# First expert's gates spread by TensorE in both expert stages of a convolution and attention hybrid

### What is the reference?

```python
def _L2_ffn_ref(x, gate_w, gate_b, W1, b1, W2, b2):      # 8 experts
    probs = softmax(xf @ gate_w + gate_b)                # xf: 2048 tokens x 64
    top2_vals, top2_idx = top_k(probs, 2)
    cw = zeros((N, 8)).at[arange(N)[:, None], top2_idx].add(top2_vals)
    for each expert e:
        h = gelu(xf @ W1[e] + b1[e])                     # 2048 x 128
        acc += cw[:, e, None] * (h @ W2[e] + b2[e])

def _L3_ffn_ref(x, gate_w, gate_b, w1, w2, w3):          # 16 experts
    probs = softmax(x @ gate_w + gate_b)
    dispatch = top two of probs, divided by their sum, zero elsewhere
    for each expert e:
        hidden = silu(x @ w1[e]) * (x @ w2[e])           # 2048 x 128
        out += dispatch[:, e, None] * (hidden @ w3[e])
```

### What does the change do?

In both stages the gates of the first expert (units 0 to 3) no longer come from DRAM. For each chunk TensorE multiplies `gT` by a matrix whose first row (of the half concerned) is ones and whose others are zero, two matmuls that put the gates on all 128 partitions of PSUM bank 4 or 5, and VectorE multiplies the hidden unit by that bank. Only two such banks exist, so the spread of chunk c waits for the weighing of chunk c - 2. The rows fetched begin with expert 1, and the slots are numbered from it. In the second stage VectorE weighs units 0 to 3 (between its products) and GpSimd starts with unit 4. There bank pair 2 of the hidden products is banks 4 and 5: units 0 to 3 now alternate between pairs 0 and 1, and unit 4, the first on pair 2, waits for four weighings. GpSimd fills the new constant `first_row` at the start.

```diff
--- before.py
+++ after.py
@@ -257,6 +257,7 @@
         nsc = sb("nsc", [P, 4])
         zeros = sb("zeros", [P, HID])
         ones64 = sb("ones64", [C, P])
+        first_row = sb("first_row", [P, 2, P])
         eyedup = sb("eyedup", [C, P])
 
         gw2 = sb("gw2", [P, EXP2])
@@ -329,8 +330,21 @@
 
         def gate_slot(which, e):
 
-            so_far = sum(f % 3 == e % 3 for f in range(EXP2)) if which == 3 else 0
-            return e % 3, so_far + e // 3 + 1
+            slot = (e - 1) % 3
+            so_far = sum((f - 1) % 3 == slot for f in range(1, EXP2)) if which == 3 else 0
+            return slot, so_far + (e - 1) // 3 + 1
+
+        def spread_bank(c):
+
+            return 4 + c % 2
+
+        def pair_of(kk):
+
+            return kk % 2 if kk < CHUNKS else (kk - 2) % 3
+
+        def before_in_pair(kk):
+
+            return next((i for i in range(kk - 1, -1, -1) if pair_of(i) == pair_of(kk)), None)
 
         def attention_steps(eng, step, in_loop=None):
 
@@ -429,9 +443,9 @@
                     sp.dma_start(rows.rearrange("e (q o n) -> o e q n", o=2, n=P)[o],
                                  gT[C * o:C * o + experts]).then_inc(S("gates_stored"), 16)
                 sp.wait_ge(S("gates_stored"), 32 * (which - 1))
-                for e in range(experts):
+                for e in range(1, experts):
                     slot, _ = gate_slot(which, e)
-                    if e >= 3:
+                    if e >= 4:
                         sp.wait_ge(S(f"f{which}_hid_ready"), CHUNKS * (e - 2))
                     for half in range(2):
                         at = slice(half * TOK // 2, (half + 1) * TOK // 2)
@@ -529,6 +543,11 @@
             gp.memset(zeros[:], 0.0).then_inc(S("zeros_ready"), 1)
             gp.wait_ge(S("zeros_ready"), 1)
             gp.memset(ones64[:], 1.0).then_inc(S("ones_ready"), 1)
+            gp.memset(first_row[:], 0.0).then_inc(S("zeros_ready"), 1)
+            gp.wait_ge(S("zeros_ready"), 2)
+            for o in range(2):
+                gp.memset(first_row[C * o:C * o + 1, o, :], 1.0).then_inc(S("ones_ready"), 1)
+                gp.wait_ge(S("ones_ready"), o + 2)
             gp.memset(b2two[:], 0.0).then_inc(S("b2_zeroed"), 1)
             gp.memset(gates[:], 0.0).then_inc(S("gates_zeroed"), 1)
 
@@ -549,7 +568,8 @@
             l3_pool(gp)
             ln_pool(gp, 3)
 
-            for kk in range(CHUNKS * EXP3):
+            gp.wait_ge(S("f3_hid_ready"), CHUNKS)
+            for kk in range(CHUNKS, CHUNKS * EXP3):
                 e, c = kk // CHUNKS, kk % CHUNKS
                 slot, filled = gate_slot(3, e)
                 gp.wait_ge(S(f"gate_row{slot}_{c // 2}"), 16 * filled)
@@ -728,7 +748,7 @@
 
                 if kk >= 2:
                     act.wait_ge(S("f3_glu"), kk - 1)
-                act.activation(act_out[:, kk % 2, :], ps[:, 2 * (kk % 3), :],
+                act.activation(act_out[:, kk % 2, :], ps[:, 2 * pair_of(kk), :],
                                ACT.Silu).then_inc(S("f3_act"), 1)
 
             act.wait_ge(S("out_loaded"), 64)
@@ -957,6 +977,17 @@
         def sums_of(c):
             return slice(C * (c % 2), C * (c % 2) + C), 6 + c // 2
 
+        def spread(pe, n, c, weighed):
+
+            pe.wait_ge(S("ones_ready"), 3)
+            pe.wait_ge(S("gT_ready"), 2 * n + max(c % 2, c // 2) + 1)
+            if c >= 2:
+                pe.wait_ge(S(weighed), c - 1)
+            for o in range(2):
+                mm = pe.matmul(ps[:, spread_bank(c), :].rearrange("p (t o n) -> p t o n", o=2, n=P)[:, :, o, :],
+                               first_row[:, o, :], gT[:, 2 * c:2 * c + 2, :], start=True, stop=True)
+            mm.then_inc(S("gates_spread"), 1)
+
         def ffn2_pe(pe):
 
             def hidden(kk):
@@ -981,7 +1012,12 @@
             for kk in range(4):
                 hidden(kk)
             gates_pe(pe, 0)
-            for kk in range(4, RING):
+            for c in range(CHUNKS):
+                if c % 2 == 0:
+                    hidden(4 + c)
+                    hidden(5 + c)
+                spread(pe, 0, c, "f2_hid_ready")
+            for kk in range(8, RING):
                 hidden(kk)
 
             def biases():
@@ -1013,11 +1049,13 @@
             def hidden(kk):
                 e, c = kk // CHUNKS, kk % CHUNKS
 
-                if kk >= 3:
-                    pe.wait_ge(S("f3_glu"), kk - 2)
+                if before_in_pair(kk) is not None:
+                    pe.wait_ge(S("f3_glu"), before_in_pair(kk) + 1)
+                if kk == CHUNKS:
+                    pe.wait_ge(S("f3_hid_ready"), CHUNKS)
                 for w in range(2):
                     for s in range(2):
-                        mm = pe.matmul(ps[:, 2 * (kk % 3) + w, :], w3hl[:, s, e, w * HID:(w + 1) * HID],
+                        mm = pe.matmul(ps[:, 2 * pair_of(kk) + w, :], w3hl[:, s, e, w * HID:(w + 1) * HID],
                                        XS[:, c * CHUNK:(c + 1) * CHUNK], start=(s == 0), stop=(s == 1))
                 mm.then_inc(S("f3_h_ready"), 1)
 
@@ -1033,8 +1071,11 @@
                 hidden(kk)
             gates_pe(pe, 1)
 
-            pe.wait_ge(S("gT_ready"), 4)
-            for kk in range(2, RING):
+            for c in range(CHUNKS):
+                spread(pe, 1, c, "f3_hid_ready")
+                if 1 <= c <= 2:
+                    hidden(c + 1)
+            for kk in range(4, RING):
                 hidden(kk)
             pe.wait_ge(S("out_loaded"), 64)
             for k in range(0, CHUNKS * EXP3, GROUP):
@@ -1652,7 +1693,14 @@
             layer_norm(1)
             gate(0)
 
-            for kk in range(CHUNKS * EXP2):
+            def weigh_first(n, c, weighed):
+                dve.wait_ge(S("gates_spread"), CHUNKS * n + c + 1)
+                tt(hid[c], hid[c], ps[:, spread_bank(c), :], ALU.mult).then_inc(S(weighed), 1)
+
+            for kk in range(CHUNKS):
+                dve.wait_ge(S("f2_act"), kk + 1)
+                weigh_first(0, kk, "f2_hid_ready")
+            for kk in range(CHUNKS, CHUNKS * EXP2):
                 e, c = kk // CHUNKS, kk % CHUNKS
                 slot, filled = gate_slot(2, e)
                 dve.wait_ge(S(f"gate_row{slot}_{c // 2}"), 16 * filled)
@@ -1671,7 +1719,10 @@
 
                 if kk >= RING:
                     dve.wait_ge(S("f3_out_chunk"), kk - RING + 1)
-                tt(hid[kk % RING], ps[:, 2 * (kk % 3) + 1, :], act_out[:, kk % 2, :], ALU.mult).then_inc(S("f3_glu"), 1)
+                tt(hid[kk % RING], ps[:, 2 * pair_of(kk) + 1, :], act_out[:, kk % 2, :], ALU.mult).then_inc(S("f3_glu"), 1)
+                for c in ((), (0,), (1,), (2, 3))[kk] if kk < CHUNKS else ():
+                    dve.wait_ge(S("f3_glu"), c + 1)
+                    weigh_first(1, c, "f3_hid_ready")
             dve.wait_ge(S("f3_out_chunk"), CHUNKS * EXP3)
             dve.tensor_copy(yfin[:, 512:1024], ps[:, 7, :]).then_inc(S("out_ready_vec"), 1)
```

### What does the profiler show before the change?

The page is one execution under the profiler, slowest core; times in us unless marked ns, Lnnn a source line. Parts: engine busy times, 40 slices in busy tenths (PEclk is TensorE's granted clock), DMA queues, the critical chain, the costliest instruction groups (busy, mean ns, idle before and its releaser), DMA issues.

```text
span 411.2 us, 6943 instructions
## 1 busy us (share of the span) xinstructions
PE 349.5 (85%) x2177; PEld 245.0 (60%) x2179; DVE 278.7 (68%) x671; ACT 214.6 (52%) x527; POOL 188.5 (46%) x186
## 2 busy tenths in 40 slices
PE   5667368999999999999789699858267999999996
PEld 2553156787888878888476244355055766666662
DVE  2758787788878878887493586587797544555441
ACT  0634357777677767778547335360324444444441
POOL 4020125545454545455416700140110499999984
PEclk9967679999999999999988799997568799999999
DMA  6916000000000000000000894000000875655531
GB/s 185 235 25 206 0 0 2 1 2 3 0 0 0 0 0 0 0 0 2 0 2 9 305 360 153 0 0 2 0 1 4 268 253 206 204 206 210 201 104 51
DMA packets 17002, 32.87 MB, mean 80 GB/s; under 512 B 6032, under 2 KB 9808, under 8 KB 16976
## 3 DMA queue, kind: packets, MB, share of 16 engines
q1 hardware_dynamic: 16976, 32.55, 24.1%
HBM read 31.83 MB, written 0.72 MB: 79 GB/s over the span
## 4 chain that ended last, share of the span: by engine, by line
PE 65%; DVE 19%; ACT 7%; issue 5%; DMA 2%; POOL 1%; SPq 0%; DVEq 0%; ACTq 0%; POOLq 0%
PE ps L1020 15%; PE ps L1028 7%; PE ps L854 7%; PE ps L881 6%; PE ps L865 5%; PE ps L976 4%; ACT va_vb L616 2%; PE ps L968 2%; DVE ln L1502 2%; PE ps L830 2%; DVE XS L379 2%; DVE negmax L1582 2%; PE ps L831 2%; PE ps L907 1%; PE ps L1111 1%
## 5 line engine op out<-in xcount | busy, mean ns | idle before, releaser
L501 POOL TENSOR_TENSOR va_vb<-va_vb,rowinv 128x512 f32<-128x512 f32 x64 | 67.1, 1049 | 72.6 <-DVE rowinv L1589 72.6
L616 ACT ACTIVATE va_vb<-ps,negmax 128x256 f32<-128x256 f32 x128 | 59.4, 471 | 11.9 <-DVE negmax L1582 11.8
L1020 PE MATMUL ps<-XS,w3hl 128*128 128x512 f32 x256 | 64.8, 413 | 0.7 <-ACT gT L587 0.7
L731 ACT ACTIVATE wy<-ps 128x512 f32<-128x512 f32 x64 | 38.2, 598 | 47.4 <-PE ps L1020 47.4
L1020 PEld LDWEIGHTS ps<-XS,w3hl 128*128 128x128 f32 x256 | 49.7, 197 | 17.5 <-issue 4.9
L1582 DVE TENSOR_REDUCE negmax<-ps 128x2 f32<-128x512 f32 x64 | 44.0, 688 | 6.4 <-PE ps L854 4.8
L854 PE MATMUL ps<-keys_gates,xcur 128*128 128x256 f32 x256 | 46.5, 304 | 2.2 <-DVE keys_gates L1574 1.4
L865 PE MATMUL ps<-consts,va_vb 128*128 128x128 f32 x256 | 39.4, 277 | 5.1 <-POOL va_vb L501 3.1
L854 PEld LDWEIGHTS ps<-keys_gates,xcur 128*128 128x128 f32 x256 | 34.3, 189 | 14.3 <-issue 11.3
L459 POOL TENSOR_TENSOR xn<-T,lnc 128x512 f32<-128x512 f32 x4 | 4.2, 1041 | 72.3 <-DVE lnc L1510 72.3
L865 PEld LDWEIGHTS ps<-consts,va_vb 128*128 128x128 f32 x256 | 29.7, 147 | 10.5 <-POOL va_vb L501 4.2
(11 more groups left out here) (321 smaller groups left out, 719.0 us busy)
## 6 DMA issues: line engine op xcount, KB each, us to landing
pT<-gates_row SPq DMA_DIRECT2D x18, 512.0 KB, 4.8
vproj<-gates_row SPq DMA_DIRECT2D x16, 512.0 KB, 4.9
gate_row_keys<-gates_row SPq DMA_DIRECT2D x14, 512.0 KB, 4.8
early<-in_f_in SPq DMA_DIRECT2D x1, 2048.0 KB, 8.8
consts<-in_consts SPq DMA_DIRECT2D x1, 816.0 KB, 5.1
x<-in_x SPq DMA_DIRECT2D x1, 512.0 KB, 3.4
w2raw<-in_f_in SPq DMA_DIRECT2D x1, 512.0 KB, 3.5
out<-in_f_out SPq DMA_DIRECT2D x1, 512.0 KB
```

The costliest lines, as they stand in the source:

```text
L501: gp.tensor_tensor(prob[:, n % 4], prob[:, n % 4], rowinv[:, n % 4, :].unsqueeze(2).broadcast_to([P, U, N]), ALU.mult).then_inc(S("p_scale ...
L616: ins = act.activation(prob[:, n % 4, u, :], ps[:, 1 + n % 2, u * N:(u + 1) * N], ACT.Exp, bias=negmax[:, n % 4, u:u + 1], accum_out=rowsu ...
L731: act.activation(act_out[:, kk % 2, :], ps[:, 2 * (kk % 3), :], ACT.Silu).then_inc(S("f3_act"), 1)
L1020: mm = pe.matmul(ps[:, 2 * (kk % 3) + w, :], w3hl[:, s, e, w * HID:(w + 1) * HID], XS[:, c * CHUNK:(c + 1) * CHUNK], start=(s == 0), stop= ...
```

### How fast was the old version?

| what | value |
|---|---|
| time, median of 3 runs | 412.44 us (412.07 to 414.43) |
| the profiled execution's own time | 413.05 us |
| its span in the trace | 411.2 us |
| TensorE busy | 349.5 us (85%) |
| VectorE busy | 278.7 us (68%) |
| ScalarE busy | 214.6 us (52%) |
| GpSimd busy | 188.5 us (46%) |
| mean granted TensorE clock | 0.913 |
| SiLU of a chunk on ScalarE (L731) | 598 ns |
| VectorE's product of a chunk with the PSUM operand (L1674) | 692 ns |
| first gate row of the first expert stage issued | 226.3 us |
| hidden unit 4 of the second stage: its SiLU begins | 322.75 us |

### What happened to the run time?

New time over old: 0.9956, so close to no change.

| what | before | after |
|---|---|---|
| time, median of 20 runs each | 413.53 us (411.78 to 415.29) | 411.65 us (409.62 to 414.88) |
| ratio after to before | | 0.9956, 95% interval 0.9939 to 0.9973 |
| span of the profiled execution | 411.2 us | 410.1 us |
| TensorE busy | 349.5 us | 352.7 us |
| mean granted TensorE clock | 0.913 | 0.921 |

The changed kernel is faster by 0.4%, that is 1.8 us (1.1 to 2.5). The small sum hides two large and opposite parts. The next two fences are windows of the trace of before and of after: us, then busy us (instructions) of each engine, granted TensorE clock, DMA share, GB/s. In each, the first line is the first expert stage, from its first hidden product to the copy of its sums, and the last the second stage, from its first hidden product to the last copy; between them lies the second attention.

The account below looks back on a forecast made before the run. The prediction took TensorE to set the end in both expert stages: 412.4 us, less 5.3 gained in the first, plus 3.8 lost in the second, gives 410.9 us, range 407.8 to 414.2.

Parts of the forecast that it names:

- Where the wait counts: Both expert stages: VectorE's 10.76 us idle in the first holds up TensorE; GpSimd's 18.89 us in the second costs nothing.
- The first stage's 5.3 us: First expert stage: hidden unit 16 starts near 236.8 us instead of 242.06, behind the first fetched row and its multiplies.
- The price of a spread: First stage, TensorE: spreading a chunk is 512 fp32 columns, 0.47 us; four cost 1.9 us, partly under ScalarE's pace.
- The second stage's 3.8 us: Second stage: slow spreads and unit 4's wait for four weighings start outputs near 337.1 us instead of 333.30; all lost.
- The feared slow outcome: Second stage: the 2.3 us gap before unit 4 keeps the clock at 0.50, products 0.8 us longer; end at 414.5 us.

### Why was the prediction right, and which of its steps missed?

The prediction said 410.9 us from 412.4, a fall of 1.5 us; measured were 411.65 us from 413.53, a fall of 1.8 us (1.1 to 2.5). The main cause of the outcome: the first expert stage gains 5.2 us because TensorE no longer stands before the first fetched gate row, and the second stage gives back 3.5 us, because there TensorE never stood for a row and only received more work and a new wait. Both parts were run alone: with the first stage changed alone the kernel took 407.89 us against 413.25 (ratio 0.9882, 0.9851 to 0.9912), with the second changed alone 417.32 us (ratio 1.0117, 1.0084 to 1.0149).

**Where the wait counts: right.** The prediction held that VectorE's 10.76 us of idle time in the first stage was on the path and GpSimd's 18.89 us in the second was not. The test is what TensorE did meanwhile. In the first stage it stood too, 4.84 us in the stage in all, and 0.69 us after the change. In the second it had 14 hidden units to compute ahead while the row came, and GpSimd, which takes 1.25 us a unit, was done in time for every output: from 317.23 us to the end of the stage the trace of before shows no wait of TensorE, so there was nothing to win.

**The first stage's 5.3 us: right in size (5.2 in the trace), and by 0.4 us wrong in what sets it.** The prediction let the first fetched row and VectorE's four multiplies behind it set the start of unit 16, the first hidden product after the first eight outputs. That path came out nearly as forecast: the last of the four ends 19.0 us into the stage (forecast 19.2), and unit 16 starts after 20.35 us (forecast 20.3). But in the trace after the change TensorE is idle for 0.69 us of these 20.35, and it comes to the outputs of units 6 and 7 only 0.4 us after their weighing:

```profile
233.72 3.22 DVE L1708 TENSOR_TENSOR hid_more<-hid_more,pT 128x512 f32<-128x512 f32 x2
...
237.35 1.03 PE L1007 MATMUL ps<-hid_more,out 128*64 128x512 f32 x4
```

(The 0.4 us is from 236.94, the end of the weighing, to 237.35.) So TensorE's own work is the longer of two nearly equal paths. With every spread computed twice, unit 16 started 3.46 us later (23.81 us into the stage instead of 20.35) and the kernel took 411.12 us instead of 407.89. Were the row the limit by more than the added work, the doubling would have vanished in its shadow. That two paths of such different kinds end within 0.4 us of each other is luck.

**The price of a spread: the term that was mis-sized.** The prediction took 0.47 us a chunk from an output product, since both move 512 columns in fp32. The doubling prices a pass at 0.22 us (3.48 us for 16), so a chunk is 0.87 us and the four are 3.5, where 1.9 was written. The row it was taken from holds outputs that run two at a time. In the changed kernel, pairs of neighbouring passes of outputs, biases and spreads, all at the full clock (start us, us from the first's start to the second's end):

```profile
404.95 0.60 PE L1066 MATMUL ps<-probT_rot,out 128*64 128x512 f32 x2
...
405.38 0.60 PE L1066 MATMUL ps<-probT_rot,out 128*64 128x512 f32 x2
```

```profile
234.55 0.38 PE L1032 MATMUL ps<-gT,b2two 64*64 64x256 f32 x2
```

```profile
224.68 0.59 PE L987 MATMUL ps<-gT,first_row 128*128 128x256 f32 x2
```

One output pass lasts 0.59 us in the trace, and two fill 0.60, so they start within 0.01 us of each other; the next two follow 0.43 us later. They belong to two chunks, whose sums lie on the lower and the upper 64 partitions of one PSUM bank. The biases pair in the same way: two passes of 0.38 us fill 0.38. A spread writes all 128 partitions, and its passes, of 0.38 us as well, follow one another: two fill 0.59, so they start 0.21 us apart. A pass thus takes 0.43 us for 512 moving columns and 0.22 for 256, and the four passes of a spread 0.87; two passes of an output take the same 0.86 us, but they serve two chunks at once. (The hidden products, whose operands are declared fp32r, need one pass per matmul, and 16 of 512 columns take 3.98 us.)

The weights that each pass loads do not set this pace. The rows of the instruction groups (count: ns least/median/most, first and last start; shape) for the weight loads of spreads and biases, both with 256 moving columns:

```profile
L987 PEld LDWEIGHTS ps<-gT,first_row x32: 186/190/337, 224.1 to 318.9; 128*128 128x128 f32 x32
...
L1032 PEld LDWEIGHTS ps<-gT,b2two x16: 129/133/133, 234.3 to 235.9; 64*64 64x64 f32 x16
```

The biases' 16 passes take 2.23 us in all, 0.14 each, which looks cheaper than a spread's 0.22; but that is the pairing, and from one pair to the next it is the same 0.22 us, with loads a third shorter. A load of 190 ns also fits into the 0.22 us from one spread pass to the next. The Trainium skill, page "TensorE: Matmul & The Clock Gate", section "LDWEIGHTS (loading the stationary operand)", has the load's time go with the number of weight columns; by its formula 128 columns are an estimated 107 ns. The trace agrees in direction (190 ns against 133 for half the columns), not in size.

This error of 1.6 us did little harm in the first stage: with spreads at the price written, TensorE would have come to units 6 and 7 sooner, and their weighing would have held it, 0.4 us earlier than now.

**The clock: a gain the prediction did not name.** A granted clock of 1.00 is 2.4 GHz, one of 0.50 is 1.2. In the first stage TensorE of the kernel before stood for 3.24 us, waiting for the first weighing, and its clock fell; these are its windows of TensorE (us, busy, clock, DMA share, GB/s):

```profile
231.00:232.00 1.00, 0.32 (x1) 0.60 1.03 320
232.00:233.00 1.00, 1.00 (x2) 0.50 0.96 365
...
237.00:238.00 1.00, 1.00 (x2) 0.50 0.83 262
238.00:239.00 1.00, 1.00 (x9) 0.98 0.96 320
```

Its first four outputs ran at half speed; the biases behind them already had the full clock. The same four outputs before and after, as windows of TensorE from their start to that of the biases:

```profile
231.68:238.03 6.35, 5.57 (x8) 0.50 0.94 345
```

```profile
232.42:234.29 1.87, 1.87 (x10) 1.00 1.04 348
```

These 4.48 us are most of the stage's 5.22; the other 0.74 us is that the first output starts 14.46 us into the stage and not 15.20. Only a part of the 4.48 is the clock's, since before the change VectorE was still weighing units 1 to 3 then. The weighing of units 2 and 3 in the kernel before:

```profile
234.30 1.28 DVE L1660 TENSOR_TENSOR hid_g<-hid_g,pT 128x512 f32<-128x512 f32 x2
```

As an estimate from the rows: unit 3 was weighed at 235.6 us, its two passes of 0.43 us at the full clock would have ended near 236.5, and they ended at 238.03, so about 1.5 us of the 5.2 are the low clock behind the wait, and the rest is what the late row held up, less what the spreads cost. The Trainium skill, same page, section "HAM oscillation — how this bites in real kernels", describes TensorE being throttled again while it waits for a transfer; the rows above agree. After the change TensorE stands for no more than 0.51 us between 218 us and the second block of hidden products, and its clock is 1.00 from 223 us on. Not every fall follows a stand, though: at the start of the stage the clock was at 0.50 in the changed kernel while TensorE was busy without a break:

```profile
219.00:220.00 1.00, 1.00 (x3) 0.50 0.00 0
```

In the second stage the prediction put all spreads and units 2 and 3 at the low clock. The windows of the changed kernel show that it came back sooner:

```profile
311.32:312.32 1.00, 1.00 (x6) 0.50 0.00 0
...
313.32:314.32 1.00, 1.00 (x4) 0.50 0.00 0
314.32:315.32 1.00, 1.00 (x6) 0.98 0.42 88
```

That is 7.7 us into the stage (306.65 to 314.33), where before it was about 12 us (311.33 to 323.4). In all three traced kernels with spreads in the second stage (the changed kernel, the second stage changed alone, and that without the weighings) the clock was back before the third spread. So two errors offset each other: the prediction wrote 0.9 us for a spread at the low clock, which is what one costs at the full clock (0.87), and it had all four at the low one; the first two took 2.55 us together (312.45 to 315.00). Before the change TensorE had first stood 0.74 us for the second half of the gates, and now the first spread fills that time; whether this is why the clock rises sooner, or whether the moment is chance, no run here separates.

**The second stage's 3.8 us: right in size (3.5), of other parts.** Unit 4's SiLU began after 15.26 us of the stage (forecast 15.5) and the first output came after 25.46 (forecast 25.8). The forecast's own terms give 4.05 us of delay and not 3.8, since it has the other eleven units take as long as before; they took 0.35 us less (10.20 instead of 10.55), at the full clock throughout, where before the clock came back only at 323.4 us, within them. The prediction had 3.6 us of slow spreads and a gap of 2.3 us before unit 4. The waits measured 1.50 us in the changed kernel (0.30 before the fourth spread, 1.20 before unit 4). With the spreads alone, the weighings and their waits taken away, the stage was 1.80 us longer than before and the kernel took 416.2 us (ratio 1.0068, 1.0042 to 1.0094); with both it was 3.75 us longer. So about half of the loss is the waits for four weighings, and half the spreads, after what the earlier clock gives back.

**The feared slow outcome** was that the gap before unit 4 would hold the clock at 0.50. It did not: the gap was 1.20 us, and the clock stayed at 1.00 through it, as in this window of the changed kernel:

```profile
319.32:320.32 1.00, 0.16 (x1) 1.00 1.06 434
```

### What carries over to other kernels?

A consumer's long wait for a transfer is worth something only where the engine that sets the end stands as well; in the traces the same change was worth 5.2 us in one stage and cost 3.5 in the other, and applied to the first stage alone it gave 4.9 us instead of 1.8. Before adding matmuls to a stage bound by TensorE, price them from a row in which such matmuls run one after another. A row whose matmuls write half of the partitions can hold two at a time and makes each look half as dear. And where a wait of TensorE is removed, count the low clock behind it too: here that was, by estimate, 1.5 of 5.2 us.

### What was not expected of the hardware?

Two fp32 passes that wrote different halves of the partitions took the time of one: 0.43 us a pair with 512 moving columns, 0.22 with 256. A pass of 256 columns took 0.22 us behind 128x128 weights (alone) as behind 64x64 weights (in pairs), all at the full clock. TensorE's clock fell during a stand of 3.2 us in the first stage but stayed at 1.00 through the changed kernel's stand of 1.2 us before unit 4.
